# Other positions for every step of every engine in a six-stage attention kernel

## The diff under test

All positions in STEPS are replaced; steps that had one position for several engines now have one for each. No instruction, wait rule, tile or buffer count is changed, and no other table; the bank that a step gets follows from the new order. Stages 2 and 4 are shown whole, of stage 5 the lines around nmt and st; stages 0, 1 and 3 are changed in the same way. A position given for an engine that does nothing in that step (for instance "d" of pq) has no effect.

```diff
...
-    2: [("xtr", 0, -14.6343, {"a": -13.6143}), ("xtl", 0, -14.3001), ("pq", 0, -13.3449, {"q": -13.244, "a": -12.3102}),
-        ("pql", 0, -12.9827), ("q0b", 0, -9.5377), ("pk", 0, -10.7263, {"q": -10.44, "a": -9.9262}), ("pkl", 0, -9.0609),
-        ("qin", 0, -6.6381), ("pen", 0, -5.7194), ("e0", 0, -8.0271), ("len", 0, -7.093), ("kin", 0, -6.0209), ("qin", 1,
-        -1.6949), ("kin", 1, -1.6559), ("pen", 1, -3.9203), ("pvv", 0, 0.5049, {"q": 1.2054, "a": 2.2072}), ("otr", 0,
-        14.4686, {"d": 15.0307}), ("res", 0, 14.8562), ("otr", 1, 15.7729, {"d": 16.8115}), ("lnA", 0, 18.4594, {"g":
-        17.3502}), ("lnB", 0, 29.3481, {"g": 26.737}), ("msk", 0, 43.3631), ("nmt", 0, 4.3526, {"g": 1.6603}), ("pvout", 0,
-        12.4445), ("pvg", 0, 11.2241, {"q": 11.2274}), ("nmt", 1, 8.1795, {"g": 3.5996}), ("pvout", 1, 15.4902), ("pvg", 1,
-        14.5677, {"q": 14.5853}), ("nat", 0, 0.8632, {"d": 1.3523}), ("st", 0, 7.7397, {"a": 9.0556}), ("nat", 1, 1.3198,
-        {"d": 1.4804}), ("st", 1, 8.0885, {"a": 9.6656}), ("nat", 2, 1.7145, {"d": 1.7138}), ("st", 2, 8.321, {"a":
-        10.114}), ("nat", 3, 2.9187, {"d": 3.3581}), ("st", 3, 9.4096, {"a": 10.6079}), ("nat", 4, 3.5747, {"d": 3.4043}),
-        ("st", 4, 10.5167, {"a": 11.7581}), ("nat", 5, 5.1095, {"d": 5.6125}), ("st", 5, 11.2342, {"a": 12.5428}), ("nat",
-        6, 5.9182, {"d": 6.7454}), ("st", 6, 12.6909, {"a": 14.0326}), ("nat", 7, 7.555, {"d": 8.1087}), ("st", 7, 14.2935,
-        {"a": 14.6694})],
...
+        2: [("xtr", 0, -14.1828, {"a": -13.7373}), ("xtl", 0, -13.941), ("pq", 0, -13.135, {"q": -12.7461, "a":
+        -11.7619, "d": 4.4439}), ("pql", 0, -12.4485), ("q0b", 0, -9.3606), ("pk", 0, -9.8946, {"q": -9.6875, "a":
+        -8.925, "d": -48.7455}), ("pkl", 0, -9.0085), ("qin", 0, -14.6587), ("pen", 0, -10.0946), ("e0", 0, -7.6894),
+        ("len", 0, -7.0525), ("kin", 0, -7.9407), ("qin", 1, -9.9447), ("kin", 1, -6.7796), ("pen", 1, -8.1744),
+        ("pvv", 0, 1.1889, {"q": 1.5282, "a": 1.712, "d": -20.5486}), ("otr", 0, 14.993, {"d": 15.3}), ("res", 0,
+        18.1765), ("otr", 1, 16.0411, {"d": 16.4502}), ("lnA", 0, 23.3946, {"g": 21.1247}), ("lnB", 0, 27.853, {"a":
+        31.0046, "g": 31.7889}), ("msk", 0, 51.2273), ("nmt", 0, 5.5118, {"g": 0.806}), ("pvout", 0, 12.6866), ("pvg",
+        0, 10.2965, {"q": 12.3464}), ("nmt", 1, 8.1999, {"g": 3.3367}), ("pvout", 1, 15.8133), ("pvg", 1, 15.0478,
+        {"q": 15.0724}), ("nat", 0, -0.1909, {"d": 0.0397}), ("st", 0, 7.4834, {"a": 8.7206}), ("nat", 1, 1.2225,
+        {"d": 1.0764}), ("st", 1, 8.3515, {"a": 9.3175}), ("nat", 2, 3.193, {"d": 3.3588}), ("st", 2, 8.8065, {"a":
+        9.445}), ("nat", 3, 3.5617, {"d": 4.6326}), ("st", 3, 10.1373, {"a": 11.8426}), ("nat", 4, 5.4112, {"d":
+        5.6085}), ("st", 4, 10.5272, {"a": 12.1021}), ("nat", 5, 5.4377, {"d": 6.1385}), ("st", 5, 12.4955, {"a":
+        12.8277}), ("nat", 6, 6.2818, {"d": 6.9758}), ("st", 6, 12.6464, {"a": 13.7004}), ("nat", 7, 6.639, {"d":
+        7.1191}), ("st", 7, 13.9026, {"a": 14.6794})],
...
-    4: [("xtr", 0, -12.2067, {"a": -11.5481}), ("xtl", 0, -11.6109), ("pq", 0, -10.6304, {"q": -10.4228, "a": -9.7842}),
-        ("pk", 0, -9.6355, {"q": -9.6316, "a": -9.4149}), ("pql", 0, -8.8505), ("pkl", 0, -7.5862), ("kin", 0, -3.3995),
-        ("qin", 0, -2.2976), ("qin", 1, 0.8111), ("kin", 1, -2.1809), ("pvv", 0, 1.6542, {"q": 1.7267, "a": 2.7504}),
-        ("otr", 0, 16.5081, {"d": 16.9647}), ("otr", 1, 17.6615, {"d": 17.5221}), ("ott", 0, 19.0738, {"a": 19.6471}),
-        ("opr", 0, 20.3225, {"q": 20.3515, "d": 21.6753}), ("lnA", 0, 34.2254, {"g": 32.9537}), ("lnB", 0, 53.8714, {"g":
-        96.4748}), ("nmt", 0, 4.2543, {"g": 0.8467}), ("pvout", 0, 12.4732), ("pvg", 0, 11.4026, {"q": 11.6895}), ("nmt", 1,
-        9.2541, {"g": 5.8177}), ("pvout", 1, 17.7156), ("pvg", 1, 16.042, {"q": 16.3637}), ("nat", 0, 0.5135, {"d":
-        1.0439}), ("st", 0, 7.8454, {"a": 7.8801}), ("nat", 1, 1.8003, {"d": 1.6786}), ("st", 1, 8.6739, {"a": 10.4194}),
-        ("nat", 2, 3.1408, {"d": 3.2198}), ("st", 2, 10.4591, {"a": 10.8712}), ("nat", 3, 3.4924, {"d": 3.9556}), ("st", 3,
-        11.1021, {"a": 11.7013}), ("nat", 4, 4.2647, {"d": 4.4493}), ("st", 4, 11.5515, {"a": 12.2861}), ("nat", 5, 5.2375,
-        {"d": 6.1311}), ("st", 5, 11.9773, {"a": 13.5328}), ("nat", 6, 5.4211, {"d": 6.1582}), ("st", 6, 13.0324, {"a":
-        13.8139}), ("nat", 7, 7.0921, {"d": 8.8828}), ("st", 7, 14.1485, {"a": 14.3372})],
...
+        4: [("xtr", 0, -12.627, {"a": -12.0043}), ("xtl", 0, -11.3157), ("pq", 0, -10.504, {"q": -9.663, "a": -9.3788,
+        "d": -43.3032}), ("pk", 0, -9.4501, {"q": -9.2636, "a": -8.5476, "d": -8.2618}), ("pql", 0, -9.0114), ("pkl",
+        0, -8.0455), ("kin", 0, -3.6919), ("qin", 0, -2.9706), ("qin", 1, -1.8674), ("kin", 1, 0.394), ("pvv", 0,
+        1.2008, {"q": 1.6022, "a": 2.2056, "d": 28.7785}), ("otr", 0, 15.2548, {"d": 15.8934}), ("otr", 1, 17.8885,
+        {"d": 18.2559}), ("ott", 0, 19.5719, {"a": 19.4579, "d": 10.3975}), ("opr", 0, 20.5875, {"q": 20.7218, "d":
+        21.1701}), ("lnA", 0, 28.6025, {"g": 27.0535}), ("lnB", 0, 48.7584, {"a": 75.1852, "g": 84.607}), ("nmt", 0,
+        4.8909, {"g": 2.9168}), ("pvout", 0, 12.6905), ("pvg", 0, 10.7784, {"q": 11.8596}), ("nmt", 1, 8.6519, {"g":
+        7.0839}), ("pvout", 1, 16.3848), ("pvg", 1, 15.7282, {"q": 15.9153}), ("nat", 0, 0.9966, {"d": 1.481}), ("st",
+        0, 8.0357, {"a": 9.5042}), ("nat", 1, 1.2917, {"d": 1.6145}), ("st", 1, 8.784, {"a": 9.7083}), ("nat", 2,
+        2.4934, {"d": 2.3068}), ("st", 2, 10.2375, {"a": 10.39}), ("nat", 3, 3.1574, {"d": 4.338}), ("st", 3, 10.6818,
+        {"a": 11.0077}), ("nat", 4, 4.3708, {"d": 4.9167}), ("st", 4, 12.3178, {"a": 13.1443}), ("nat", 5, 5.4607,
+        {"d": 6.7765}), ("st", 5, 12.7909, {"a": 13.1577}), ("nat", 6, 6.3165, {"d": 6.8227}), ("st", 6, 13.546, {"a":
+        13.5022}), ("nat", 7, 6.7292, {"d": 7.3365}), ("st", 7, 14.5676, {"a": 15.2625})],
...
-    5: [("ldn", 0, -21.179), ("clnA", 0, -16.4979, {"g": -19.4247}), ("clnB", 0, -14.9926), ("ctr", 0, -13.5275, {"a":
...
-        ("ff2", 0, 29.3652, {"d": 30.9732}), ("nmt", 0, 4.4998, {"g": 2.9761}), ("pvout", 0, 12.2712), ("pvg", 0, 11.3457,
-        {"q": 11.8484}), ("nmt", 1, 9.8708, {"g": 8.4155}), ("pvout", 1, 15.672), ("pvg", 1, 15.1361, {"q": 15.1503}),
-        ("nat", 0, 0.8879, {"d": 1.0395}), ("st", 0, 7.1175, {"a": 7.5597}), ("nat", 1, 2.9076, {"d": 2.389}), ("st", 1,
-        7.6172, {"a": 7.8825}), ("nat", 2, 3.1459, {"d": 2.9195}), ("st", 2, 8.7576, {"a": 9.1505}), ("nat", 3, 3.336, {"d":
...
+        5: [("ldn", 0, -21.6215), ("clnA", 0, -18.0336, {"g": -20.3025}), ("clnB", 0, -16.0343), ("ctr", 0, -14.1318,
...
+        27.1347}), ("store", 0, 243.0821), ("ff1", 3, 26.891, {"q": 27.09, "a": 27.5208}), ("ff2a", 0, 26.0238),
+        ("ff2a", 1, 26.7812), ("ff2a", 2, 29.9258), ("ff2", 0, 30.2122, {"d": 29.6521}), ("nmt", 0, 5.169, {"g":
+        2.0426}), ("pvout", 0, 11.7943), ("pvg", 0, 11.5874, {"q": 11.5983}), ("nmt", 1, 9.9004, {"g": 4.2381}),
+        ("pvout", 1, 16.3352), ("pvg", 1, 15.2189, {"q": 15.6336}), ("nat", 0, 1.1285, {"d": 1.4954}), ("st", 0,
+        7.1535, {"a": 8.3188}), ("nat", 1, 2.3591, {"d": 2.4533}), ("st", 1, 8.574, {"a": 8.3845}), ("nat", 2, 3.0609,
...
```

More of the change, by code:

```diff
@@ L80 @@
 STEPS = {
-    0: [("ldt", 0, -18.3636), ("pq", 0, -11.6913, {"q": -10.2153, "a": -10.4312}), ("pql", 0, -10.0394), ("pk", 0, -9.935,
-        {"q": -9.9244, "a": -9.3575}), ("pkl", 0, -8.8542), ("kin", 0, -6.2048), ("qin", 1, -2.64), ("qin", 0, -8.9971),
-        ("kin", 1, -5.0139), ("pen", 0, -5.1604), ("pvv", 0, -0.3446, {"q": -0.039, "d": 0.9498}), ("pvt", 0, 2.4724, {"a":
[3 rows of a table removed]
-        11.3467), ("pvg", 0, 10.2448, {"q": 10.3168}), ("nmt", 1, 7.0606, {"g": 1.2596}), ("pvout", 1, 16.2424), ("pvg", 1,
[8 rows of a table removed]
-        ("qin", 1, -3.3446), ("qin", 0, -4.037), ("kin", 1, -3.5847), ("pvv", 0, 0.0058, {"q": 1.2933, "d": 1.6339}), ("pb",
[6 rows of a table removed]
-        {"g": 41.091}), ("msk", 0, 55.3384), ("nmt", 0, 4.0877, {"g": 1.6509}), ("pvout", 0, 12.3445), ("pvg", 0, 10.9699,
-        {"q": 11.0148}), ("nmt", 1, 8.1832, {"g": 5.124}), ("pvout", 1, 15.841), ("pvg", 1, 14.9584, {"q": 15.145}), ("nat",
[5 rows of a table removed]
-        ("hlo", 1, 28.6258), ("hlo", 2, 32.126), ("hlo", 3, 32.2961)],
@@ L124 @@
[L124 to L128, removed]
[3 rows of a table removed]
-        37.2859}), ("lnB", 2, 54.086, {"g": 49.4688}), ("nmt", 0, 2.6187, {"g": 0.1191}), ("pvout", 0, 13.2768), ("pvg", 0,
[8 rows of a table removed]
-        ("qin", 0, -2.2976), ("qin", 1, 0.8111), ("kin", 1, -2.1809), ("pvv", 0, 1.6542, {"q": 1.7267, "a": 2.7504}),
-        ("otr", 0, 16.5081, {"d": 16.9647}), ("otr", 1, 17.6615, {"d": 17.5221}), ("ott", 0, 19.0738, {"a": 19.6471}),
```

(30 more changed lines are left out.)

## What the kernel has to compute

```python
qh = q.reshape(b, lq, H, -1).transpose(0, 2, 1, 3)
kh = k.reshape(b, lv, H, -1).transpose(0, 2, 1, 3)
vh = v.reshape(b, lv, H, -1).transpose(0, 2, 1, 3)
dh = qh.shape[-1]
scores = jnp.einsum('bhqd,bhkd->bhqk', qh, kh) / jnp.sqrt(jnp.float32(dh))
attn = jax.nn.softmax(scores, axis=-1)
o = jnp.einsum('bhqk,bhkd->bhqd', attn, vh)
o = o.transpose(0, 2, 1, 3).reshape(b, lq, -1)
return o @ wo.T
...
q = _ln(q, g_sa, b_sa)
q = q + _mha(q, q, q, sa_wq, sa_wk, sa_wv, sa_wo)
q = _ln(q, g_qca, b_qca)
k = _ln(k, g_kca, b_kca)
v = _ln(v, g_vca, b_vca)
q = q[..., :D] + _mha(q, k, v, ca_wq, ca_wk, ca_wv, ca_wo)
h = _ln(q, g_out, b_out)
h = jax.nn.relu(h @ ffn_w1.T + ffn_b1) @ ffn_w2.T + ffn_b2
return q + h
```

## Baseline

| | before |
|---|---|
| time, median of 3 (lowest, highest) | 2460.05 us (2456.91, 2465.18) |
| profiled execution, its span | 2468.1 us |
| TensorE (matmul) busy | 2353.1 us, 95% |
| VectorE busy | 1891.6 us, 77% |
| ScalarE busy | 1453.6 us, 59% |
| GpSimd busy | 1100.0 us, 45% |
| mean granted TensorE clock | 0.989 |

### One profiled run, no edit

How to read it: one execution, slowest core, us unless ns; L and a number is a source line. 1 busy time by engine, 2 the same in 40 slices (tenths; PEclk the granted TensorE clock), 3 DMA queues, 4 the chain that set the end, 5 groups by cost and what they waited for, 6 DMA issues and landing times.

```text
span 2468.1 us, 74288 instructions
## 1 busy us (share of the span) xinstructions
PE 2353.1 (95%) x29536; PEld 1830.1 (74%) x29536; DVE 1891.6 (77%) x4532; ACT 1453.6 (59%) x2321; POOL 1100.0 (45%) x1606
## 2 busy tenths in 40 slices
PE   6999999999999999999999999998999999999997
PEld 5777776788888778788766666666666678888876
DVE  6999998767777766777788888876788776666662
ACT  2545455555555554555566777665666677666664
POOL 1333433434444443554456787864234443333220
PEclk8999999999999999999999999999999999999999
DMA  7544433211111111322233222223222221111120
GB/s 204 135 123 116 108 91 95 91 64 67 64 63 61 45 56 49 116 89 89 87 104 101 93 82 91 73 77 127 90 86 86 94 72 60 60 63 64 60 84 14
DMA packets 138423, 209.26 MB, mean 85 GB/s; under 512 B 43857, under 2 KB 52321, under 8 KB 138082
## 3 DMA queue, kind: packets, MB, share of 16 engines
q1 hardware_dynamic: 113506, 201.03, 24.9%
q0 software_dynamic: 24576, 3.49, 1.1%
HBM read 40.70 MB, written 4.19 MB: 18 GB/s over the span
## 4 chain that ended last, share of the span: by engine, by line
PE 82%; DVE 9%; DMA 3%; issue 3%; ACT 2%; POOL 2%; SPq 0%; DVEq 0%; ACTq 0%
PE ps L685 20%; PE ps L688 14%; PE ps L928 12%; PE ps L757 9%; PE ps L1027 8%; PE ps L739 7%; PE ps L675 4%; DVE mx L1384 3%; PE ps L747 2%; DMA q_st<-shifts_t 2%; PE ps L678 2%; PE ps L762 2%; POOL q_st L1511 1%; PE ps L857 1%; ACT pt L1112 1%
## 5 line engine op out<-in xcount | busy, mean ns | idle before, releaser
L1112 ACT ACTIVATE pt<-ps 128x1024 f32<-128x1024 f32 (+1 forms) x768 | 751.6, 990 | 353.1 <-PE ps L757 235.8
L1511 POOL DMA_DIRECT2D q_st<-shifts_t x768 | 457.0, 600 | 825.8 <-DVE shifts_t L1396 824.8
L1384 DVE TENSOR_REDUCE mx<-ps 128x4 f32<-128x1024 f32 x560 | 675.6, 1217 | 182.8 <-PE ps L739 170.9
L757 PE MATMUL ps<-q_st,k_st 64*128 64x256 f32 (+1 forms) x3072 | 360.7, 316 | 32.2 <-DMA q_st<-shifts_t 20.8
L928 PE MATMUL ps<-pt,vaug 128*32 128x256 f32 (+1 forms) x6144 | 366.3, 377 | 3.6 <-ACT vT L1101 1.3
L739 PE MATMUL ps<-k_st,q_st 64*128 64x256 f32 (+1 forms) x3072 | 333.5, 300 | 17.4 <-ACT pt L1112 4.5
L757 PEld LDWEIGHTS ps<-q_st,k_st 64*128 64x128 f32 x3072 | 234.0, 187 | 134.8 <-issue 68.4
L739 PEld LDWEIGHTS ps<-k_st,q_st 64*128 64x128 f32 x3072 | 235.9, 188 | 71.0 <-issue 40.4
L928 PEld LDWEIGHTS ps<-pt,vaug 128*32 128x32 f32 x6144 | 182.6, 110 | 123.7 <-issue 17.2
L1162 ACT ACTIVATE hT<-ps,cols 128x256 f32<-128x256 f32 x288 | 121.1, 474 | 181.2 <-PE ps L688 126.3
L1027 PE MATMUL ps<-down_hi,hT_r 64*128 64x256 f32 x2048 | 210.4, 284 | 7.0 <-DVE hT_r L1300 6.6
(11 more groups left out here) (154 smaller groups left out, 4799.6 us busy)
## 6 DMA issues: line engine op xcount, KB each, us to landing
q_st<-qk SPq DMA_DIRECT2D x576, 128.0 KB
k_st<-qk SPq DMA_DIRECT2D x576, 128.0 KB, 2.1
q_st<-shifts_t POOLq DMA_DIRECT2D x768, 4.0 KB, 1.9
weights<-in_weights SPq DMA_DIRECT2D x19, 512.0 KB, 4.6
cT<-in_ctx_t SPq DMA_DIRECT2D x32, 256.0 KB, 2.9
cn<-in_ctx SPq DMA_DIRECT2D x32, 256.0 KB, 2.8
xT<-in_x_t SPq DMA_DIRECT2D x16, 256.0 KB, 3.1
xn<-in_x SPq DMA_DIRECT2D x16, 256.0 KB, 3.4
```

Source lines behind the costliest of these rows:

```text
L757: return nc.tensor.matmul(scores_of(e)[:, j, kh, 0:S - q0], lhs, rhs, start=kh == first, stop=last)
L1112: nc.scalar.activation(pt[:, g % PT_SLOTS, :, 0:used], scores_of(e).rearrange("p j a b -> p j (a b)")[:, :, 0:used], ACT.Exp, scale=SCALE) ...
L1384: last = nc.vector.reduce_max(out, found, AX)
L1511: nc.gpsimd.dma_start(rows[:, b], shifts_t[32 * b:32 * b + 32, i, :]).then_inc(split_in[rot][i], 16)
```

## Expected

The prediction took TensorE to bound the kernel. From 2460 us it took 13 us of waits and 5 us of clock and added 7 us of new waits: 2449 us, between 2424 and 2480 us.

## Timing with the edit

| | before | after |
|---|---|---|
| time, median (lowest, highest) | 2461.62 us (2456.91, 2465.18) | 2500.03 us (2496.88, 2501.60) |
| profiled execution, its span | 2468.1 us | 2495.1 us |
| TensorE idle in that span | 115.0 us | 157.2 us |
| mean granted TensorE clock | 0.989 | 0.984 |

A forecast was written before the change was run, and what follows sets the result against it.

The forecast's parts named there:

- TensorE is the bound: Whole kernel: TensorE busy 344.81 of 350 us and 367.94 of 400 us; only idle time and clock can move.
- Stage 4 gains 18 us: Stage 4: 13 us of waits gone and 5 us of clock taken back, from widening nmt 1 to st 4.
- the term of the waits: Stage 4: 13 of the 15.4 us TensorE waits for the row maxima's transfer into q_st are gone.
- the term of the clock: 1600 to 2000 us, nearly all stage 4: the clock costs 12 us, of which 5 come back.
- the two distances: Stage 4: nmt 1 to st 4 widens from 2.30 to 3.67 units; nmt 0 to st 0 stays at 3.14.
- The new waits: Stages 2 and 5, shorter nmt 0 to st 0, and stage 2's keys' transfer: together estimated at 7 us lost.
- The shorter way of the maxima: Stages 2 and 5: nmt 0 to st 0 shrinks to 1.97 and 1.98 units, 5.1 us, bringing new waits.
- the strongest way to the slower side: Stage 2: qin 1 issues ahead of kin 0; if 16 items wait 2.1 us, 34 us, giving 2476 us.
- The 4.3 us put on the maxima's way: nmt: VectorE instructions, four GpSimd issues of 600 ns and 1.9 us to landing, at least 4.3 us.
- Start and end stay as they are: Start and end of the kernel: left as they are, with no term in the sum.

## Afterwards

### Why the prediction was wrong

It forecast 2449 us (2424 to 2480), a gain, and 2500 us came. Step by step:

- TensorE is the bound, and idle time and clock are what can move: right. TensorE is idle 42.2 us more, and the two stages that moved most moved with the clock too.
- Stage 4 gains 18 us (13 of waits, 5 of clock), because the step that turns the row maxima round now stands 9.6 us ahead of the transposed scores that need them: the term of the waits held, the term of the clock was too small. The waits for the maxima's transfer in that stage fell from 14.7 to 1.1 us. But the stage fell by 37.1 us: 18.5 us of idle time, as other waits went too, and 18.6 us of TensorE's busy time, with the clock up from 0.96 to 1.00. Of the two distances only the second half's was widened; the first half's, which the prediction took as left alone, shrank from 3.59 to 3.14 units, and the waits fell all the same. With only those scores moved back to the old distance the stage took 18.9 us more, 14.3 us of it idle time, of which half was a wait for exponentials and not for the maxima. So the cause named carries a part of the gain, and what gave the rest is open.
- The new waits, from shorter distances in stages 2 and 5 and from the DMA queue in stage 2, were "estimated at 7 us" together: this is the step that failed. Stage 2 alone lost 41.6 us: 31.1 us of idle time, and 10.5 us of matmuls that took longer at a clock of 0.95. The shorter way of the maxima, one of the two reasons given, cost next to nothing: in stage 2 TensorE waited 3.5 us for that transfer, before 3.6 us, and 5.4 us once the keys' waits were taken away. The other reason, the queue, was the loss. It was named as the strongest way to the slower side and priced at 34 us, 16 waits of 2.1 us; the waits measured 31.2 us, but in 12 pieces of 0.8 to 4.9 us, so that the nearness of the two sums is in part luck, and the price had no term for the clock. In the forecast it had only a share of the 7 us. What was missing is the time that the SyncE queue takes to issue: the distance of 5.0 us, from the last transposed scores of the item two before to the first scores that need the keys (5.3 us at the 22.3 us that an item of stage 2 took before), was set against the 2.1 us of the keys' landing alone. Eight issues of about 0.62 us stand ahead of the last key transfer: 5.1 us, and 2.0 us to its landing, 7.2 us in all, some 2 us more than the distance. Issue times of 0.6 us stand in the trace of before as well, so this sum could have been made beforehand. The 4.3 us put on the maxima's way counts one issue too many: a landing is counted from the start of its issue, so three issues of 0.6 us and the landing of the fourth make 3.7 us.
- Start and end stay as they are: stage 5, which holds the end, went from 520.2 to 514.6 us, but stage 0, which holds the start, lost 18.5 us, 14.9 us of it idle time, spread over several waits (the largest growths: 0.2 to 4.5 us for the maxima's transfer, 0 to 3.8 us that end with VectorE's work on queries and keys, 0 to 3.4 us for a transfer into the keys' tile). With its old positions on all engines but the SyncE queue the kernel took 2555.2 us and stage 0 446.1 us, so no run explains the loss.

The main cause of the slower time is thus one place in the order of stage 2: the keys of the first half stand in the SyncE queue behind the queries of the second half, which wait for the last scores of the item two before. With the keys moved ahead of those queries again, and all else new, the kernel took 2454.3 us in place of 2500.0 us, and 0.9966 of the kernel before (0.9950 to 0.9982). With the queue left and the waiting step moved 1.05 units later it took 2464.9 us. So this place costs some 46 us, and the rest of the new layout gains some 9 us: stages 4 and 5 gain more than stages 0, 1 and 3 lose.

### What to carry to other kernels

A DMA queue is an engine with an order of its own: whatever stands behind a transfer that waits is late by that wait and by the issue time of all in between, here 0.62 us for each. Before a step is moved forward, count the issues between the event that releases the queue and the transfer needed, add the landing from the start of that transfer's own issue, and set the sum against the distance: here 7.2 us against 5.3 us. Leave a margin, as single landings of keys took up to 4.0 us in the run with that step moved later. Look at the granted clock as well: the stage that gained the waits fell from 1.00 to 0.95 and stood at 1.00 again without them, and the stage that lost its waits rose from 0.96 to 1.00. Idle time alone does not tell the clock, as stage 5 before had 28.3 us of it at 1.00.

### What the runs showed of the hardware that was not expected

An instruction of VectorE with 2 results a partition took up to 4.52 us. q0col, an addition of two slices in SBUF, took 223 ns on average before and 1064 ns after (busy us, then mean ns of one):

```profile
L1330 DVE TENSOR_TENSOR q0col<-qk 128x2 f32<-128x2 f32 x32 | 7.1, 223 | 0.5
...
L1339 DVE TENSOR_TENSOR q0col<-qk 128x2 f32<-128x2 f32 x32 | 34.1, 1064 | 0.0
```

VectorE's timeline after shows one:

```profile
1139.87 1.95 DVE L1339 TENSOR_TENSOR q0col<-qk 128x2 f32<-128x2 f32 x1
1141.86 0.22 DVE L1340 TENSOR_TENSOR q0blk<-headsel,q0col 128x64 f32<-128x64 f32 x1
```

and GpSimd's timeline of the same time:

```profile
1139.33 1.16 POOL L1520 DMA_DIRECT2D q_st<-shifts_t  x2
1140.50 1.29 POOL L1541 TENSOR_TENSOR xn<-xn,on 128x512 f32<-128x512 f32 x1
```

The addition ends at 1141.82, just after GpSimd's own (1141.79). This is so throughout: 21 of the 32 after took 0.99 us or more, and each of them stood beside such a 128x512 instruction of GpSimd and ended within 0.03 us of its end; the 11 others stood beside none and took 0.12 to 0.15 us. The Trainium skill ("SBUF — State Buffer", section "Who interferes with whom") states that a VectorE instruction with two SBUF inputs contends with a GpSimd instruction that reads SBUF; the trace agrees here. The same growth is in the page after for the subtraction that splits the feed-forward activations (both inputs in SBUF), before and after:

```profile
L1300 DVE TENSOR_TENSOR hT_r<-hT,hT_r 128x512 fp32r<-128x512 f32 x128 | 87.0, 689 | 46.4 <-ACT hT_r L1162 42.7
...
L1309 DVE TENSOR_TENSOR hT_r<-hT,hT_r 128x512 fp32r<-128x512 f32 x128 | 119.9, 938 | 33.5 <-ACT hT_r L1171 26.4
```

After, 28 of the 128 took 1.47 to 3.40 us, each beside such an instruction of GpSimd; the other 100 took at most 0.70 us, and 92 of these stood beside none. Before, all 128 took at most 0.70 us and none stood beside one. TensorE waited 17.4 us for this subtraction in all, before 6.6 us, and all of the growth lies in stage 1 (10.8 us), which lost 6.3 us. The traces thus show which instructions met; no run moved one of them by itself, so what the meeting costs the kernel is not shown.
